# Causal attention before a mixture of experts: the fill of DRAM rows and weights in parts, and the first strips issued from two queues

### What is the reference?

```python
def _L0_ffn_ref(x, w_qkv, w_o, g1, b1, wg, w1, bb1, w2, bb2, g2, b2):
    B, S, D, H, E, K, F = (1, 128, 128, 16, 8, 2, 512)
    ...
    scores = jnp.einsum('bhqd,bhkd->bhqk', q, k) / jnp.sqrt(jnp.float32(hd))
    causal = jnp.tril(jnp.ones((s, s), bool))
    scores = jnp.where(causal, scores, jnp.finfo(scores.dtype).min)
    attn = jax.nn.softmax(scores, axis=-1)
    o = jnp.einsum('bhqk,bhkd->bhqd', attn, v)
    o = o.transpose(0, 2, 1, 3).reshape(b, s, d) @ w_o
    h = layernorm(x + o, g1, b1)
    probs = jax.nn.softmax(h @ wg, axis=-1)
    topv, topi = jax.lax.top_k(probs, K)
    topv = topv / topv.sum(-1, keepdims=True)
    w = (topv[..., None] * jax.nn.one_hot(topi, E, dtype=h.dtype)).sum(-2)
    h1 = jax.nn.gelu(jnp.einsum('bsd,edf->ebsf', h, w1) + bb1[:, None, None, :])
    y = jnp.einsum('ebsf,efd->ebsd', h1, w2) + bb2[:, None, None, :]
    moe = jnp.einsum('ebsd,bse->bsd', y, w)
    return layernorm(h + moe, g2, b2)

x = L0_attn_q_x
x = x + 0.5 * _L0_ffn_ref(_layernorm(x, axis=-1), ...)
x = x + _L0_attn_ref(_layernorm(x, axis=-1), ...)
x = x + 0.5 * _L0_ffn_ref(_layernorm(x, axis=-1), ...)
```

### What does the change do?

`fill` becomes a function of a part number: parts 0 to 7 are `w2` of one expert, 8 is `w1`, 9 and 10 the two biases, 11 to 14 the cleared rows. One part is issued behind the strips of each of the groups 1 to 15 of `f1`. The 24 transfers of group 0's strips, in both stages, are split: ScalarE's queue issues those of heads 0 and 2, SyncE's queue those of heads 1 and 3. ScalarE waits for the zeroing and the split of the projections ahead of them, as SyncE does.

```diff
+FIRST_FILLED = 16 - FILLS
...
-        def fill(sp):
-            sp.dma_start(weights[:, 0:F].rearrange("(e p) f -> e p f", p=P), w1).then_inc(s_fill, 16)
-            for e in range(E):
-                sp.dma_start(weights[e * P:(e + 1) * P, W2_AT:BB1_AT].rearrange("p (c d) -> p c d", c=FC),
-                             w2[e].rearrange("(c p) d -> p c d", p=P)).then_inc(s_fill, 16)
...
-            for g in range(GROUPS_OF):
-                sp.dma_start(rows_in[g].rearrange("(a p) d -> p a d", p=P),
+        def fill(sp, i):
+
+            if i < E:
+                sp.dma_start(weights[i * P:(i + 1) * P, W2_AT:BB1_AT].rearrange("p (c d) -> p c d", c=FC),
+                             w2[i].rearrange("(c p) d -> p c d", p=P)).then_inc(s_fill, 16)
+            elif i == E:
+                sp.dma_start(weights[:, 0:F].rearrange("(e p) f -> e p f", p=P), w1).then_inc(s_fill, 16)
...
+            else:
+
+                sp.dma_start(rows_in[i - E - 3].rearrange("(a p) d -> p a d", p=P),
                              mask[:, 0:P].rearrange("p (a d) -> p a d", a=1).to_broadcast([P, BLOCKS * ROWS // P, D])).then_inc(s_fill, 16)
...
+            def load_strip(eng, n, h, parts):
+
+                g = n % NG
+                head = slice(HD * (g * G4 + h), HD * (g * G4 + h) + HD)
+                for r in parts:
+                    rows_ = slice(STRIP * h + r * HD, STRIP * h + r * HD + HD)
+                    eng.dma_start(qs[rows_, g, :].bitcast(F32), Q_PARTS[r][head, 0, :].bitcast(F32)).then_inc(strips[g], 16)
+                    eng.dma_start(ka[rows_, g, :].bitcast(F32), K_PARTS[r][head, 1, :].bitcast(F32)).then_inc(strips[g], 16)
...
                     for it in SCHEDULE:
                         n = it.n
+                        if it.kind == "L" and n == 0:
+
+                            act.wait_ge(zeroed, 1)
+                            act.wait_ge(split, 4)
+                            for h in range(0, G4, 2):
+                                load_strip(act, n, h, range(3))
...
                         if it.kind == "L":
-                            if tag == "f1" and n == 3:
-                                fill(sp)
...
                             for h in range(G4):
-                                head = slice(HD * (g * G4 + h), HD * (g * G4 + h) + HD)
-                                for r in range(3):
-                                    rows_ = slice(STRIP * h + r * HD, STRIP * h + r * HD + HD)
-                                    sp.dma_start(qs[rows_, g, :].bitcast(F32), Q_PARTS[r][head, 0, :].bitcast(F32)).then_inc(strips[g], 16)
-                                    sp.dma_start(ka[rows_, g, :].bitcast(F32), K_PARTS[r][head, 1, :].bitcast(F32)).then_inc(strips[g], 16)
+                                if n or h % 2:
+                                    load_strip(sp, n, h, range(3))
+                            if tag == "f1" and n >= FIRST_FILLED:
+
+                                fill(sp, n - FIRST_FILLED)
```

More of the change, by code:

```diff
@@ L519, in ffn @@
             experts(tag)
-        def fill(sp):
-            sp.dma_start(weights[:, 0:F].rearrange("(e p) f -> e p f", p=P), w1).then_inc(s_fill, 16)
-            for e in range(E):
-                sp.dma_start(weights[e * P:(e + 1) * P, W2_AT:BB1_AT].rearrange("p (c d) -> p c d", c=FC),
-                             w2[e].rearrange("(c p) d -> p c d", p=P)).then_inc(s_fill, 16)
[L526 to L529, removed]
-            for g in range(GROUPS_OF):
-                sp.dma_start(rows_in[g].rearrange("(a p) d -> p a d", p=P),
+        def fill(sp, i):
[4 more added lines that the diff above has]
+                sp.dma_start(weights[:, 0:F].rearrange("(e p) f -> e p f", p=P), w1).then_inc(s_fill, 16)
+            elif i == E + 1:
+                sp.dma_start(weights[:, BB1_AT:BB2_AT].rearrange("(e p) c -> p e c", p=P),
+                             fcols[:, 0:E * FC].rearrange("p (e c) -> p e c", e=E)).then_inc(s_fill, 16)
+            elif i == E + 2:
+                sp.dma_start(weights[:, BB2_AT:WIDE].rearrange("(e p) d -> e p d", p=P),
+                             bb2.rearrange("e (a d) -> e a d", a=1).to_broadcast([E, P, D])).then_inc(s_fill, 16)
+            else:
+                sp.dma_start(rows_in[i - E - 3].rearrange("(a p) d -> p a d", p=P),
                              mask[:, 0:P].rearrange("p (a d) -> p a d", a=1).to_broadcast([P, BLOCKS * ROWS // P, D])).then_inc(s_fill, 16)
```

### What did one profiled run look like?

One profiled execution on the slowest core, in us unless ns is written; L12 is line 12 of the kernel. 1 busy time (PEld: TensorE's weight loads), 2 busy tenths in 40 slices (PEclk: granted clock), 3 DMA queues, 4 the chain that ended last, 5 costly groups with the idle time before them and its releaser, 6 DMA issues. The chain is left out here.

```text
span 2185.9 us, 37423 instructions
## 1 busy us (share of the span) xinstructions
PE 1668.3 (76%) x11682; PEld 1023.6 (47%) x11682; DVE 1394.4 (64%) x4516; ACT 1189.0 (54%) x2877; POOL 690.4 (32%) x930
## 2 busy tenths in 40 slices
PE   3478999999858666769766449999999984976680
PEld 1223333433348665658545223333343334966680
DVE  5557888889251466776697457787788925353342
ACT  2156787877525535646532217777677762554350
POOL 1012232322262343543343012222232226244623
PEclk9579999999759778989888658898899986987895
DMA  3382212120039542636100021212202002975681
GB/s 81 58 196 40 41 24 46 18 43 1 1 100 326 165 160 79 200 93 207 42 10 1 10 43 26 43 27 31 39 16 45 1 1 100 351 228 193 226 286 33
DMA packets 132062, 198.36 MB, mean 91 GB/s; under 512 B 21106, under 2 KB 95900, under 8 KB 131868
## 3 DMA queue, kind: packets, MB, share of 16 engines
q1 hardware_dynamic: 91736, 164.35, 27.2%
q0 software_dynamic: 8192, 16.79, 2.5%
q10 hardware_dynamic: 31940, 14.85, 2.4%
HBM read 137.96 MB, written 33.31 MB: 78 GB/s over the span
## 5 line engine op out<-in xcount | busy, mean ns | idle before, releaser
L713 ACT ACTIVATE f_pt<-ps 128x512 f32<-128x512 f32 (+3 forms) x1536 | 658.9, 501 | 304.5 <-PE ps L666 296.3
L757 DVE CUSTOM_DVE_ANT_0 f_junk<-ps,sb_mask 128x256 bf16<-128x256 f32 (+3 forms) x1024 | 451.1, 486 | 136.8 <-PE ps L637 133.5
L666 PE MATMUL ps<-f_qt,f_ka 32*128 32x512 f32 (+3 forms) x1536 | 452.2, 457 | 34.0 <-ACT f_pt L713 31.6
L637 PE MATMUL ps<-f_ka,f_qs 32*128 32x512 f32 (+3 forms) x1536 | 354.2, 469 | 70.9 <-DMA f_ka<-f_raw 39.5
L680 PE MATMUL ps<-f_pt,f_va 128*9 128x512 f32 (+3 forms) x3072 | 349.7, 530 | 0.1
L763 DVE TENSOR_REDUCE f_partial<-ps 128x2 f32<-128x1024 f32 x256 | 309.5, 1219 | 30.6 <-PE ps L637 28.7
L666 PEld LDWEIGHTS ps<-f_qt,f_ka 32*128 32x128 f32 x1536 | 209.4, 192 | 232.8 <-ACT f_pt L713 196.1
L1185 ACT ACTIVATE f_experts_h<-ps,f_experts_wb 128x128 f32<-128x128 f32 x736 | 210.2, 375 | 188.3 <-PE ps L1066 179.5
L637 PEld LDWEIGHTS ps<-f_ka,f_qs 32*128 32x128 f32 x1536 | 153.5, 197 | 310.3 <-DVE f_partial L763 80.6
L816 POOL TENSOR_TENSOR sb_gate<-sb_cst 128x1 f32<-128x1 f32 x256 | 49.4, 193 | 680.1 <-ACT f_pt L713 680.1
L1076 PE MATMUL ps<-f_experts_wb,f_experts_h 128*128 128x128 f32 x1472 | 212.4, 291 | 29.3 <-ACT f_experts_h L1185 15.2
(11 more groups left out here) (170 smaller groups left out, 2050.1 us busy)
## 6 DMA issues: line engine op xcount, KB each, us to landing
f_experts_wb<-weights SPq DMA_DIRECT2D x184, 578.0 KB, 5.4
f_experts_xb<-rows_in SPq DMA_DIRECT2D x184, 64.0 KB, 5.1
rows_out<-f_experts_yb ACTq DMA_DIRECT2D x184, 64.0 KB
f_qs<-f_hi SPq DMA_DIRECT2D x256, 32.0 KB
f_ka<-f_hi SPq DMA_DIRECT2D x256, 32.0 KB
rows_in<-sb_mask SPq DMA_DIRECT2D x4, 1472.0 KB
f_xt<-sb_ft SPq DMA_DIRECT2D x8, 512.0 KB, 2.9
f_qs<-f_raw SPq DMA_DIRECT2D x128, 32.0 KB
```

What stands on the lines that cost most here:

```text
L637: last = nc.tensor.matmul(ps[:, c0:c0 + kk1 - kk0], qs[strip(h), g, i * P:(i + 1) * P], ka[strip(h), g, kk0:kk1], start=True, stop=True)
L666: nc.tensor.matmul(bank(bank_at(it, a), width), ka[strip(h), g, j * P:(j + 1) * P], qt[strip(h), n % 2, c0:c0 + width], start=True, stop=T ...
L713: nc.scalar.activation(pt[:, slot(n, it.x), head_of(it, a), 0:width], bank(bank_at(it, a), width), ACT.Exp, scale=SCALE).then_inc(bank_don ...
L757: last = nc.vector.tensor_tensor_reduce(junk[:, it.du % 2, a, 0:width], ps[:, at + a * BANK:at + a * BANK + width], mask[:, BANK - width:B ...
```

### What were the times without the change?

| what | value |
|---|---|
| time, median of 3 runs | 2180.34 us (2170.51 to 2184.57) |
| the profiled execution | 2187.69 us, span 2185.9 us |
| busy over the span | PE 76%, DVE 64%, ACT 54%, POOL 32% |
| 60 to 80 us: PE, DVE, ACT busy; granted clock; DMA share | 3.50, 4.18, 0.00 us of 20; 0.50; 0.32 |
| 80 to 100 us | 14.01, 19.79, 0.04 us; 0.50; 0.31 |
| 100 to 120 us | 18.03, 12.62, 12.40 us; 0.65; 0.85 |
| 120 to 140 us | 19.27, 14.52, 10.92 us; 0.66; 1.02 |
| 140 to 160 us | 11.57, 11.59, 11.39 us; 0.88; 0.75 |
| 160 to 180 us | 12.35, 7.19, 8.45 us; 0.70; 0.15 |
| 180 to 200 us | 19.18, 16.92, 15.90 us; 1.00; 0.21 |

### Faster or slower?

The edit saved 1.6% of the run time.

With the change the kernel takes 2150.61 us (median of 20 runs, 2139.36 to 2178.21) against 2188.40 us before (20 runs beside them, 2170.51 to 2207.21). The ratio is 0.984, with a 95% interval of 0.9819 to 0.9861: about 35 us less (30 to 40 us). The profiled execution took 2150.56 us, its span is 2148.3 us. One of the 20 with the change, 2178.21 us, ran in a slower state of the chip and is left out of the ratio. In the other 19 the time goes with the mean granted clock, from 2139.36 us at 0.868 to 2161.08 us at 0.853; a straight line through them gives about 1.3 us for each 0.001.

A forecast was written before the change was run, and what follows sets the result against it. The prediction took one DMA queue issuing in order, no engine, to bound the kernel where the change acts. From 2180.3 us it subtracted 16 (strips), 15.3 (xt) and 2 (clock), giving 2147 us, range 2133 to 2163 us.

The forecast's parts named there:

- 16 us from the first strips on two queues: Start of each attention stage: twelve of 24 strips on ScalarE's queue bring the last issue about 8 us earlier, 16 us in all.
- 15.3 us from xt: First attention stage: xt, issued near 120 us instead of 164.29 behind the fill, ends TensorE's 15.3 us idle.
- 2 us from the granted clock: After the standstill for xt, 160 to 180 us: the clock, 0.70 before, should stay near 1.00, an estimated 2 us.
- its smaller loss: Start of the stages: two queues share the DMA engines, first strips land only 4 us earlier, about 2155 us; no chance given.
- the DMA engines are 0.32 busy in that stretch, so two queues should fit: While the first group's strips load, the low DMA share was taken as room for a second queue, 8 us each stage.
- No later strip and no later xt became late: Opposite case, first stage: fill parts delay later strips or xt, exposing all 38.3 us of issue, about 2185 us; no chance given.
- 38.3 us of issue off the path: Fifteen fill parts still cost 38.3 us of issue, but behind strips loaded several groups ahead: nothing on the path.

### Why was the prediction right in its sum and wrong in two of its terms?

The prediction was 2147 us, within 2133 to 2163, from three terms: 16 us from the first strips on two queues (8 us in each stage), 15.3 us from xt (the second batch element's input to the projections) no longer queued behind the fill, and 2 us from the granted clock. Measured were 2150.6 us against 2188.4, about 35 us less by the ratio. The sum came out, but only the middle term was right in size. That it came out is luck: a strip term less than half as large was offset by a gain elsewhere, which goes with the clock and which the prediction did not have. The prediction had named two queues that share the DMA engines, 4 us in each stage, as its smaller loss, at about 2155 us; that is close to what the strips did. With the measured 7.0 us for the strips its own sum is 2156 us, and 2164 us if it starts from the 2188.4 us measured beside the change.

**The main cause: what stood ahead of xt on the queue.** Before, SyncE's queue issued the whole fill ahead of the fourth group's strips and the second batch element's xt, so xt went out at 164.29 us and TensorE stood idle 15.26 us, with ScalarE and VectorE running dry behind it (8.45 and 7.19 of 20 us busy). With the change xt goes out at 118.20 us and the projection waits for nothing. The group in which it lies takes 30.6 us in place of 48.0: 17.4 us, 15.3 of wait and 2.1 that go with the low clock behind the standstill (0.70 from 160 to 180 us before, 1.00 after), as forecast. With the fill in parts alone that group took 30.6 us (the kernel 2171.1 us against 2183.1), and with the fill in one block merely moved behind xt it took 30.6 us as well (2162.4 us), though the DMA engines were then 0.96 busy for 40 us beside it. With two queues alone and the fill left ahead of xt, TensorE still waited 4.9 us for xt (2178.2 us). It is the order, not the bytes and not the parts.

**The step that failed: "the DMA engines are 0.32 busy in that stretch, so two queues should fit".** From this the prediction took 8 us for each stage, the time by which the last of the first group's 24 strip transfers is issued earlier. Two queues do issue them in 9.0 us in place of 16.2. But the first score came 14.5 us behind the first issue in both stages, against 17.9 and 18.2 us before: 3.3 and 3.7 us, not 8 and 8. The share is a mean over 16 engines. With two queues it rose to 0.52 and stayed there flat, at 66 GB/s, from 64 to 72 us, as it would if these transfers used about half of the engines and kept them occupied. 24 transfers of 32 KB at 66 GB/s take 11.9 us by estimate, longer than their issue, so the transfers and no longer the issue set the pace. But 66 GB/s is not all that the engines can move: from 60 to 62 us, with two queues just at work, it was 86 GB/s at a share of 0.45. What slows the transfers as more of them are under way stays open, since no run changed their number of rows or the memory rows that they share. When the transfers moved half the bytes, the share was 0.22 and the first score came 10.6 us behind the first issue, 3.9 us sooner; when the next group's strips were held back until these had landed, it came only 0.5 us sooner, so the next group explains little of it. Each transfer reads and writes 8 rows. The Trainium skill, page "DMA: Bandwidth & Descriptors", section "Why a DMA increments its semaphore by 16 and not by 1", says that a transfer is spread over the largest number of engines, up to 16, that divides the outermost dimensions of its source and its destination. For 8 rows that would be 8 engines by estimate, and the share that stays near 0.52 of sixteen agrees. The same page of the Trainium skill, section "Issuing engines are not separate DMA queues", says that issuing from several engines saves only time on the issuing sequencer, since the transfers run on the same DMA engines. The trace agrees: the issue became 7.2 us shorter, and the first score came 3.3 us sooner.

**The term that was too small: the clock.** The forecast counted 2 us, at the one standstill that goes, and there the trace has 2.1; it put nothing for the clock anywhere else. In the two profiled executions the 16 groups of the second attention stage took 502.6 us against 512.7, with the same program from the first score on. One of these groups took 35.3 us at a granted clock of 0.81 before, that is partly at 1.2 GHz in place of 2.4, and 30.6 us at 1.00 after, with TensorE busy for 97% or more of both. Such low spells move from kernel to kernel: the first group of the first stage took 73.0 us in the change and 74.9 us before, but 79.9 us with the fill in parts alone, 81.8 us with two queues alone and 84.2 us with the next group held back. The mean clock of the change is 0.862 (median of 20 runs); with the fill in parts alone it is 0.8525, with two queues alone 0.8505, with the fill in one block moved alone 0.8585, and before 0.854 and 0.846 on two chips. With both effects and the fill in one block it is 0.864, and that kernel takes 2145.7 us. The part of the 35 us that the two effects do not give, 35 - 17.4 - 7.0 = about 11 us (6 to 15 by the interval of the ratio), is put down to the clock. The size fits: among the executions of the change the time falls by about 1.3 us for each 0.001 of the mean clock, so 0.862 in place of 0.854 would be some 10 us by estimate, although a part of that rise is only that the standstills themselves, at a low clock, are gone from the mean. That the higher clock belongs to the change is not shown: the medians are highest in the two kernels with both effects, but in the one trace of the kernel with the fill merely moved the second stage took 499.4 us, less than in the change. What sets the low spells is open.

**What cost nothing, as forecast.** No later strip and no later xt became late: TensorE's wait for strips is again only the two at the stages' starts, and the experts' stage starts 23.5 us sooner in the trace and waits for no fill. The forecast let the parts cost 38.3 us of issue off the path; issued apart they take only about 9 us (0.44 to 0.74 us each). In the block before, the first issue took 0.63 us and the last four 3.5 to 6.2 us each, so it is the issues behind many others that are long.

### What carries over to other kernels?

Before splitting or speeding up a bulk transfer, look at what a queue issues in order behind it: here a load of 512 KB that was needed soon stood behind a fill whose first use came over 450 us later, and moving the fill as one block was worth as much as cutting it into parts. A DMA share of 0.32 is not two thirds of room: count the rows of a transfer, and see at which share it goes flat and what rate is left there. Where a kernel's clock comes and goes, read the gain group by group from the trace, and expect the whole to differ from the sum by the clock.

### What did the runs show of the hardware that was not expected?

- With two queues at work, the DMA share of transfers with 8 rows (SBUF to SBUF) goes flat at 0.52 and 66 GB/s, after 86 GB/s at 0.45 from 60 to 62 us; one queue alone, at one issue every 0.67 us, holds it at 0.32 (49 GB/s).
- The same 15 fill transfers occupy SyncE's queue for 38.3 us when issued in one block and about 9 us when issued one behind each group's strips.
- The first group of the first stage, with the same instructions, took 73.0 us in the change and 84.2 us when the next group's strips were held back; from about 25 us on, TensorE was over 93% busy in both, at a granted clock of 0.76 and of 0.51.
